# Neighbour maximum over a sparse graph: 12 PSUM tiles in a group in place of 16, the third and fourth levels of two chunks summed in one bank

## What was changed

The first and second levels keep their tiles, one for each of the 8 chunks. The third and fourth levels of chunk r and of chunk r + 4 now share one tile (r is 0 to 3): one bank takes the sum of r's third and the fourth of r + 4, the other bank the sum of r's fourth and the third of r + 4. A sum is the same as the separate values as long as no row has both a third neighbour in the one chunk and a fourth in the other. Whether any row has is counted beforehand (`over_room`, a matmul in `count_row`); where one has, the fourth level of both chunks is shut for that pair, and its neighbours go the way of the further ones. This count decides the compare value `third_level`, from which the fourth level's one-hot matrices are made (`last_picks`).

The numbering of the next group moves from the second half of a group to its first half; the further neighbours move to the point before the last tile, and use the banks of the numbering; the small counts get a PSUM bank of their own. The order of ScalarE's, VectorE's and GpSimd's work is rearranged to fit, and the loads of the first two groups are reordered.

```diff
-        pick = sb("pick", [P, 2, STATIC, HQ, GN], BF16)
+        pick_low = sb("pick_low", [P, PAIR, NQ, GN], BF16)
+        pick_high = sb("pick_high", [P, PAIR, NQ, GN], BF16)
...
+            def gather_low(k, q):
+                if q % HQ == 0:
                     pe.wait_ge(split_pool, 2 * (k - k % 2 + q // HQ + 1))
+                free_tile(k, q)
+                for level in range(PAIR):
                     if q % HQ == 0:
+                        pe.wait_ge(low_done, LOWS * k + 2 * (q // HQ) + level + 1)
+                    made = add_chunk(k, got[q % 2][:, level, :], q, pick_low, level, True, True)
+                made.then_inc(got_done, 1)
+
+            def gather_high(k, r):
+                free_tile(k, NQ + r)
+                pe.wait_ge(high_done, HIGHS * k + 2 + r + 1)
+                for level in range(PAIR):
+                    bank = got[(NQ + r) % 2][:, level, :]
+                    add_chunk(k, bank, r, pick_high, level, True, False)
+                    made = add_chunk(k, bank, HALF + r, pick_high, 1 - level, False, True)
+                made.then_inc(got_done, 1)
...
+            def add_chunk(k, bank, chunk, pick, level, first, last):
+                for part in range(PARTS):
+                    made = nc.tensor.matmul(bank, hpart[:, (k // 2) % 2, chunk, part, :], pick[:, level, chunk, :],
+                                            start=(first and part == 0), stop=(last and part == PARTS - 1))
+                return made
...
             def count_row(g):
+                for c in range(2):
+                    last = nc.tensor.matmul(small[0:1, COUNTS + HALF * NT * c:COUNTS + HALF * NT * (c + 1)], most[:, c:c + 1],
+                                            id_f[0:HALF * NT, 0:HALF * NT], start=True, stop=True)
+                last.then_inc(most_row, 1)
+                pe.wait_ge(over_done, g + 1)
+                nc.tensor.matmul(small[:, SHUT:SHUT + HALF], ones_b[0:HALF * NT, :], over_pair[:], start=True, stop=True).then_inc(shut_row, 1)
...
+            def over_room(g):
+                act.wait_ge(counting, COUNT_OPS * (g + 1))
+                wait(act, shut_row, g)
+                nc.scalar.activation(over[:], in_both[:], ACT.Relu, bias=room_neg[:, 0:1],
+                                     accum_out=over_sum[:]).then_inc(over_summed, 2)
+                act.wait_ge(over_summed, 2 * (g + 1))
+                nc.scalar.activation(over_pair[:], pair_of[:], ACT.Copy, scale=over_sum[:, 0:1]).then_inc(over_done, 1)
...
             for k in range(G):        # TensorE
+                number_at = (1, 3, 5, 6) if k > 0 else (4, 5, 6, 7)
+                cut_at = 0 if k > 0 else 4
+                for i in range(TILES):
+                    if i < NQ:
+                        gather_low(k, i)
+                    else:
+                        gather_high(k, i - NQ)
+                    if i == 0:
                         count_row(k)
+                    if i == cut_at and k + 1 < G:
+                        cut(k + 1)
+                    if i in number_at and k + 1 < G:
+                        for q in range(PAIR):
+                            number(k + 1, PAIR * number_at.index(i) + q)
+                    if i == 2 and k > 0:
                         finish(k - 1)
+                    if i == 4 and k + 2 < G:
+                        row_of_degrees(k + 2)
+                    if i == 5:
                         turn_h(k)
+                    if i == TILES - 2:
+                        gather_more(k)
...
+            def low_picks(g, half, level):     # VectorE, 2048 elements
+                v.tensor_scalar(pick_low[:, level, HQ * half:HQ * (half + 1), :], rank[:, g % 2, HQ * half:HQ * (half + 1), :],
+                                MARK + level, None, ALU.is_equal).then_inc(low_done, 1)
+            def high_picks(g, half):           # 2048 elements
+                v.tensor_scalar(pick_high[:, 0, HQ * half:HQ * (half + 1), :], rank[:, g % 2, HQ * half:HQ * (half + 1), :],
+                                MARK + PAIR, None, ALU.is_equal).then_inc(high_done, 1)
+            def last_picks(g, r):              # 1024 elements
+                dve.wait_ge(levels_done, g + 1)
+                v.tensor_scalar(pick_high[:, 1, :, :].rearrange("p (c r) n -> p c r n", c=2)[:, :, r, :],
+                                rank[:, g % 2, :, :].rearrange("p (c r) n -> p c r n", c=2)[:, :, r, :],
+                                third_level[:, r:r + 1], None, ALU.is_equal).then_inc(high_done, 1)
+            def maxima(k, i):
+                dve.wait_ge(got_done, TILES * k + i + 1)
+                wait_taken(dve, k, i - 2)
+                v.tensor_tensor(acc[:, k % 2, i % 2, :, :], acc[:, k % 2, i % 2, :, :], got[i % 2][:], ALU.max).then_inc(max_done, 1)
...
             for k in range(G):        # ScalarE
+                for n in range(2 if k > 0 else 0):
+                    start_maxima(k, n)
...
+                    ranks(k + 1, 3)
+                select(k)
+                if k + 2 < G:
+                    normalise(k + 2)
+                    first_part(k + 2)
+                if k + 3 < G:
+                    absolute(k + 3, 2)
+                if k + 1 < G:
+                    over_room(k + 1)
```

More of the change, by code:

```diff
@@ L49, in gnn_layer @@
     G = B * N // GN
-    NP = STATIC // PAIR
+    HALF = NT
+    TILES = NQ + HALF
+    OWN = TILES - 2
+    CLOSED = 4096.0
     XB = 8
@@ L108, in gnn_layer @@
         long_i = sb("long_i", [1, 2], I32)
[L110 to L113, removed]
+        last_row = sb("last_row", [HALF * NT, 2, P], BF16)
+        above = sb("above", [HALF * NT, 2, P], BF16)
+        in_chunk = sb("in_chunk", [HALF * NT, 2, P], BF16)
+        clipped = sb("clipped", [HALF * NT, 2, P], BF16)
+        in_both = sb("in_both", [HALF * NT, P], BF16)
+        over = sb("over", [HALF * NT, P], BF16)
+        over_sum = sb("over_sum", [HALF * NT, 1], F32)
+        pair_of = sb("pair_of", [HALF * NT, HALF], F32)
+        over_pair = sb("over_pair", [HALF * NT, HALF], BF16)
+        room_neg = sb("room_neg", [HALF * NT, 1], F32)
+        most = sb("most", [HALF * NT, 2], F32)
         counts = sb("counts", [1, NQ], F32)
+        third_level = sb("third_level", [P, HALF], F32)
+        shut = sb("shut", [1, HALF], F32)
         extra = sb("extra", [1, NQ], F32)
@@ L119, in gnn_layer @@
         more = sb("more", [1, 2, 16], I32)
-        got = [pb(f"got{n}", [P, PAIR, GN], F32) for n in range(NP)]
-        got_more = pb("got_more", [P, GN], F32)
+        got = [pb(f"got{n}", [P, PAIR, GN], F32) for n in range(2)]
         prefix = pb("prefix", [P, PAIR, GN], F32)
         misc = pb("misc", [P, GN], F32)
+        small = pb("small", [P, GN], F32)
+        DEGREES, COUNTS, SHUT = 0, P, 2 * P
         adj_in = [sem("adj_in0"), sem("adj_in1")]
@@ L161, in gnn_layer @@
         counts_done = sem("counts_done")
+        over_summed = sem("over_summed")
+        over_done = sem("over_done")
+        shut_row = sem("shut_row")
+        levels_done = sem("levels_done")
         key_step = sem("key_step")
@@ L178, in gnn_layer @@
         LN_OPS = 2 * NT + 2
-        KEY_OPS = 4
-        CONSTS = 8
+        KEY_OPS = 8
+        COUNT_OPS = 4
+        LOWS = 4
+        HIGHS = 2 + HALF
+        CONSTS = 11
         block = ctx.enter_context(nc.Block())
@@ L215, in further_items @@
                 with eng.Fori(0, active) as t:
-                    key = eng.value_load(more[0:1, par, bass.ds(t, 1)], min_val=0, max_val=NQ * (P - STATIC) + NQ - 1)
-                    with eng.Fori(0, key // NQ) as level:
-                        item(key % NQ, level)
+                    key = eng.value_load(more[0:1, par, bass.ds(t, 1)], min_val=0, max_val=2 * NQ * (P - STATIC + 1) + 2 * NQ - 1)
+                    first = STATIC - (key // NQ) % 2
+                    with eng.Fori(0, key // (2 * NQ)) as level:
+                        item(key % NQ, level + first)
                 eng.nop()
@@ L237, in _ @@
                 sp.dma_start(adj_i[:, 0, t, :], adj_g[:, 0, t, :]).then_inc(adj_first[t], 16)
[L238 to L241, removed]
+            sp.dma_start(xs[:, 1, :, :], x_g[:, 1, :, :]).then_inc(x_second, 16)
             def turn_adj(g):
@@ L251, in _ @@
             turn_adj(0)
+            load_adj(1)
+            sp.dma_start(xs[:, 2:4, :, :], x_g[:, 2:4, :, :]).then_inc(x_in, 16)
+            sp.dma_start(w_t[:, :, :], w.rearrange("(two p) o -> p two o", p=P)).then_inc(w_in, 16)
+            sp.dma_start(b_t[0:1, :], b.rearrange("(one o) -> one o", one=1)).then_inc(w_in, 16)
             load_adj(2)
-            turn_adj(1)
-            load_adj(3)
             def load_rows(g):
@@ L268, in _ @@
             load_rows(0)
+            turn_adj(1)
+            load_adj(3)
             for k in range(G):
@@ L307, in _ @@
             g_.memset(keep_neg[:], -float(KEEP)).then_inc(consts, 1)
-            g_.iota(level_neg[:], pattern=[[-1, P]], base=-int(MARK), channel_multiplier=0,
```

(153 more changed lines are left out.)

161 lines of the change are left out of this document (56 added, 105 removed).

## The computation

```python
h = relu(layernorm(x))                       # x: (8, 1024, 128)
mask = adj != 0                              # about 5 neighbours in a row, itself among them
idx = the first 25 neighbours of each row    # top_k by position
agg = feats[idx].max(axis=2)                 # never below 0, as h is not negative
out = relu(concat([h, agg], -1) @ W + b)     # W: (256, 128)
result = x + out
```

## The kernel as it stood

| | before |
|---|---|
| median of 3 runs | 566.55 us (564.14 to 568.85) |
| profiled execution | 565.44 us, span 563.6 us |
| mean granted TensorE clock | 0.955 of full speed |
| PE busy | 468.6 us (83%) |
| DVE busy | 456.9 us (81%) |
| ACT busy | 273.8 us (49%) |
| POOL busy | 110.4 us (20%) |
| chain that ended last, by engine | issue 27%, DVE 26%, PE 25%, ACT 7%, DMA 5% |
| chain that ended last, by line | PE got L615 17%, DVE acc L786 16%, DVE pick L736 6% |

### Profiler output for the unedited kernel

The page is one execution under the profiler, slowest core; times in us unless marked ns, Lnnn a source line. Parts: engine busy times, 40 slices in busy tenths (PEclk is TensorE's granted clock), DMA queues, the critical chain, the costliest instruction groups (busy, mean ns, idle before and its releaser), DMA issues.

```text
span 563.6 us, 8096 instructions
## 1 busy us (share of the span) xinstructions
PE 468.6 (83%) x2096; PEld 207.9 (37%) x2146; DVE 456.9 (81%) x689; ACT 273.8 (49%) x470; POOL 110.4 (20%) x169
## 2 busy tenths in 40 slices
PE   0167998989699599887979989699999899899884
PEld 0022343443334235343334434334343435353432
DVE  1167997989599398984968999599989999999863
ACT  5462545555465564545645464564545453433310
POOL 2112030302103003030120303013131304040100
PEclk9997998999899799996999999899999999999986
DMA  8997091634408118071351717317281406000000
GB/s 288 294 272 220 1 224 39 141 123 82 162 21 225 37 20 244 17 209 38 46 179 40 216 46 149 116 38 225 36 229 27 68 4 93 1 20 2 0 21 19
DMA packets 94131, 59.59 MB, mean 106 GB/s; under 512 B 69249, under 2 KB 85890, under 8 KB 94082
## 3 DMA queue, kind: packets, MB, share of 16 engines
q1 hardware_dynamic: 94082, 59.00, 40.8%
HBM read 37.88 MB, written 4.19 MB: 75 GB/s over the span
## 4 chain that ended last, share of the span: by engine, by line
issue 27%; DVE 26%; PE 25%; ACT 7%; DMA 5%; ACTq 4%; SPq 2%; POOL 2%; another core or an unknown queue 1%; DVEq 1%; POOLq 0%
PE got L615 17%; DVE acc L786 16%; DVE pick L736 6%; DMA adj_i<-in_adj_dram 3%; ACT off_by L477 3%; PE got_more L629 2%; DMA last_row<-rank 2%; SPq L248 2%; PE misc L642 2%; PE prefix L561 1%; ACT pick_more L480 1%; ACTq L216 1%; ACT acc L440 1%; DMA xs<-in_x_dram 1%; PE misc L658 1%
## 5 line engine op out<-in xcount | busy, mean ns | idle before, releaser
L615 PE MATMUL got<-pick,hpart 128*128 128x512 bf16 x1499 | 367.8, 386 | 20.7 <-DVE acc L786 16.1
L786 DVE TENSOR_TENSOR acc<-acc,got 128x1024 f32<-128x1024 f32 x224 | 268.5, 1213 | 23.9 <-PE got L615 21.8
L615 PEld LDWEIGHTS got<-pick,hpart 128*128 128x128 bf16 x1536 | 143.6, 99 | 208.9 <-DVE acc L786 40.9
L736 DVE TENSOR_SCALAR pick<-rank 128x2048 bf16<-128x2048 bf16 x128 | 99.5, 779 | 3.4 <-DVE acc L786 2.5
L407 ACT CAST rank<-prefix 128x1024 bf16<-128x1024 f32 x60 | 60.7, 1012 | 82.8 <-issue 65.3
L394 ACT ACTIVATE adj_a<-adj_i 128x1024 bf16<-128x1024 int32 x64 | 67.6, 1056 | 5.6 <-DMA adj_i<-in_adj_dram 5.4
L345 POOL TENSOR_SCALAR above<-last_row 32x128 bf16<-32x128 bf16 x16 | 14.7, 916 | 255.2 <-DMA last_row<-rank 255.2
L561 PE MATMUL prefix<-maskT,tri_rank 128*128 128x512 bf16 x128 | 51.2, 403 | 16.0 <-DVE maskT L815 11.8
L477 ACT ACTIVATE off_by<-rank,level_neg x27 | 19.5, 722 | 72.4 <-issue 61.4
L629 PE MATMUL got_more<-pick_more,hpart 128*128 x69 | 24.1, 455 | 32.3 <-ACT pick_more L480 17.8
L798 DVE TENSOR_TENSOR acc<-acc,got_more 128x512 f32<-128x512 f32 x27 | 18.6, 688 | 34.9 <-PE got_more L629 18.6
(11 more groups left out here) (67 smaller groups left out, 293.3 us busy)
## 6 DMA issues: line engine op xcount, KB each, us to landing
adj_i<-in_adj_dram SPq DMA_DIRECT2D x15, 2048.0 KB, 8.7
out_dram<-y SPq DMA_DIRECT2D x16, 256.0 KB, 2.6
xs<-in_x_dram SPq DMA_DIRECT2D x13, 256.0 KB, 3.9
adj_i<-in_adj_dram SPq DMA_DIRECT2D x4, 512.0 KB, 6.7
maskT<-adj_a SPq DMA_TRANSPOSE x64, 3.3
xs<-in_x_dram SPq DMA_DIRECT2D x1, 768.0 KB, 10.2
last_row<-rank SPq DMA_DIRECT2D x16, 8.0 KB, 1.8
w_t<-in_L_gnn_W_dram SPq DMA_DIRECT2D x1, 128.0 KB
```

The source lines that it names most:

```text
L615: last = nc.tensor.matmul(got[n][:, i, :], hpart[:, (k // 2) % 2, q, part, :], pick[:, q // HQ, j, q % HQ, :], start=(part == 0), stop=(pa ...
L736: v.tensor_scalar(pick[:, half, j, :, :], rank[:, g % 2, HQ * half:HQ * (half + 1), :], MARK + j, None, ALU.is_equal).then_inc(pick_done, 1)
L786: v.tensor_tensor(acc[:, k % 2, n, :, :], acc[:, k % 2, n, :, :], got[n][:], ALU.max).then_inc(max_done, 1)
```

## Timing with the edit

Change in run time: -4.4%.

| | before | after |
|---|---|---|
| median | 566.71 us (564.14 to 568.85, 4 runs) | 542.24 us (540.39 to 543.64, 4 runs) |
| ratio, 95% interval | | 0.9556 [0.9526, 0.9585] |
| profiled execution | 565.44 us, span 563.6 us | 540.39 us, span 538.5 us |
| mean granted TensorE clock | 0.955 | 0.981 |
| PE busy | 468.6 us | 453.6 us |

The kernel is 24.5 us faster, about half of the 48 us of the forecast. From the page of the kernel after: the chain that ended last by engine, and the groups that answer to the earlier trace rows.

The account below looks back on a forecast made before the run. The prediction took DVE and PE to share the pace before, and PE to set it afterwards. Shorter groups and 1 us net from items make some 3 us in each of 16 groups, about 48 us: 518 us, range 497 to 543.

Parts of the forecast that it names:

- DVE and PE share the pace: Before the change, in a 29.8 us group with one further item, DVE has about 28 us of work, nearly filling it.
- From 29.8 to about 26.5 to 27.5 us a group: Group length after four of 14 maxima go: the gain is this distance, some waits left, not the full 4.8 us.
- PE's sum of 26 us: PE's work per group: 96 matmuls 20.7 us, numbering 1.7, closing layer 2.2, plus small matmuls, about 26 us.
- The forecast's sum: Shorter groups plus a net 1 us a group from further items: some 3 us in each of 16 groups, about 48.
- DVE comes to some 23.5 us: DVE's work per group after losing four maxima, about 4.8 us, with the number of one-hot elements unchanged.
- PE sets the pace afterwards: After the change PE, needing about 26 us a group against DVE's some 23.5, was to determine the group's length.
- Further items at 0.7 to 1 us each: Items moved before the last tile, ScalarE's part made earlier: nearer 0.7 to 1 us each instead of about 2.5.
- 1 us in each of 16 groups: Net gain counted for the further items in every group, with a few items added by shut pairs.
- Little change at the two ends: The kernel's start and end, outside the gain of some 3 us in each of 16 groups, were to change little.
- The rival: New count late, or delayed by ScalarE: PE stands 4 us or more every group, about 575 us; slower by over 1% 0.08.

## Looking back

### Why the forecast held, with half of its gain

The kernel went from 566.7 to 542.2 us, ratio 0.9556 [0.9526, 0.9585]; the forecast was 518 us with a range of 497 to 543. That the range held, by 0.8 us, is luck: 5.4 us of the gain come from the reordered loads, which the forecast put at nothing, and without them the time is 547.7 us. The main cause of the measured outcome: taking 4 of 14 maxima out of a group relieves DVE, but TensorE was almost as full (26.6 of 28.5 us), so a group without further items is only 0.7 us shorter. Nearly half of the gain, 11.7 of 24.5 us, comes from the further items (neighbours past the fourth in a chunk, handled one by one), and part of the rest from the start.

- **"DVE and PE share the pace": right, and its consequence was undersized.** A group without a further item took 28.5 us, with PE busy for 26.6 and DVE for 27.0. With four maxima cut short in the kernel before and nothing else changed, DVE lost 3.6 us in such a group and the group 1.1 (27.35 us); the kernel took 547.7 us. That is what the relief is worth by itself, 19 us in all.
- **"From 29.8 to about 26.5 to 27.5 us a group": the step that failed.** The 29.8 us belong to a group with one further item; without one it was 28.5. The change brought a group without items to 27.8 us, 0.7 less, and one with one item from 29.7 to 28.5, 1.1 less, where 2.3 to 3.3 were forecast. PE's sum of 26 us was right (26.1 busy); what was missed are the waits that stay and the new ones. At a group's start PE now waits 0.39 us for the count's input and 0.75 us at a branch behind it, and 0.38 us before the first high tile. A group without items is thus 0.4 us longer than with the maxima cut short in the old order. That these waits are the cause of that difference is read from the timeline; moving them was not tried. The forecast's sum also took 3 us a group where its parts, 2.3 to 3.3 and 1 for the items, make 3.3 to 4.3; with those it would have been 53 to 69 us of gain and not 48, further from the 24.5 measured.
- **"DVE comes to some 23.5 us": 1 us too low.** It fell from 27.0 to 24.5. The one-hot matrices, put down as unchanged, rose from 99.5 to 126.2 us in all: they are ten a group where they were eight, four of them small, and the same operation took 0.67 us with GpSimd idle and 1.36 beside two of its operations, while GpSimd's own work rose from 110.4 to 152.7 us. That GpSimd is the cause was not tested.
- **That PE sets the pace afterwards: right, but by about 1 us only.** With 16 of 96 matmuls a group left out, 3.5 us of PE's work, the kernel took 528.8 us: 0.8 us a group, and 0.9 in one that ran at full clock in both. DVE, busy for 24.6 of 27 us then, is the next to hold it: the next group's first tile waits there for a maximum that DVE takes behind a row of work without a gap.
- **Further items at 0.7 to 1 us each: the direction was right, the price was not.** With the items left out, the kernel before took 505.5 us and the changed one 492.6. So 27 items cost 61.4 us before and 31 cost 49.6 after: 2.3 and 1.6 us each. ScalarE's part is now done ahead, as forecast, and items of the same chunk now start 0.4 to 1.3 us apart where it was 2.2 to 2.8; but two items of different chunks still start up to 2.8 us apart on TensorE, as before. They did so still when DVE's maximum for each was cut from 0.69 to 0.17 us (541.1 us in all), so this is not the chain through DVE; by the trace it is the loop on TensorE's sequencer, 16 instructions from one such item to the next, which the forecast did not count. Part of the price is the clock: in the profiled executions the granted clock was at half (1.2 GHz) between the end of the first group and the last tile for 34 us before and 10 after, and never with the items left out. TensorE was busy for 27.7 and 10.1 us of that, so at most some 14 and 5 us of the price are clock (an estimate, half of the busy time); no run separates them. The net gain of 11.7 us is below the 16 that 1 us in each of 16 groups makes.
- **"Little change at the two ends": wrong.** The first group's transposes no longer stand behind a 2 MB load, and the work on its masks began at 15.5 us in place of 23.4. With that order alone undone the changed kernel took 547.7 us, 5.4 more.
- **The rival, a late count that stalls PE for 4 us in every group, to about 575 us: did not come.** The count waits 0.39 us. (4 us in 16 groups against a gain of 48 would make some 582 us.)

In sum: of 24.5 us about 11.7 belong to the items, and 12.9 are there without them. In the traces without items, 12.3 us apart, the start has 3.1, groups 2 to 16 have 10.4, and the end takes 1.1 back; in the kernels with their items the first group ended 6.9 us earlier (65.4 in place of 72.3), its one item included. How the start and the groups share the 12.9 us is thus known to some 2 us.

### What to carry to other kernels

Before taking work from the busiest engine, add up the next one's work in a group that has no special case in it: the distance between that sum and the group's length bounds the gain. Take such a base from a group of the kind that the change acts on, not from one with an extra item in it. In a load queue, what the first result needs goes ahead of what only the second one needs.

### What the runs showed of the hardware

- The items' matmuls, 0.81 us for three at full clock, leave PE standing 0.9 to 1.7 us between them; in the group with four the granted clock then fell to 0.50 (1.2 GHz), the three matmuls took 1.44 us and the 12 of the next tile 3.83 us in place of 2.75. So items cost more than their own gaps. The Trainium skill, "TensorE: Matmul & The Clock Gate", section "What's actually happening", says that "the default state is throttled, and activity releases the throttle"; this row agrees, as the granted clock was 1.00 while PE was busy for 7.39 of 7.50 us ahead of the items, and fell behind the gaps.
- A releaser in the waits can be beside the point: 17.1 us of PE's waits before items were put down to DVE's maximum, and making that maximum four times shorter changed neither the distances between the items nor, beyond the spread of the runs, the time. The rows of the engine's sequencer showed what the waits did not: a loop of 16 instructions, 1.47 us of work spread over 2.5 us, one of them a register load of 0.31 us.
